# Cross-attention and a routed expert layer: routing per batch inside attention, one program per engine, tiles written out

### Which function is being tuned?

```python
x = x + xattn(_layernorm(x), ctx_1024, ...)           # clip(scores, -11, 11), softmax, @ Wo + bo
xf = _layernorm(x)
logits = xf @ Wg
top_vals, top_idx = jax.lax.top_k(logits, 2)
comb = einsum(one_hot(top_idx), softmax(top_vals)) * alpha
for e in range(8):
    hdn = _layernorm(xf, ln_w[e], ln_b[e])
    a = gelu(hdn @ fc1_w[e] + fc1_b[e])               # 256 -> 1024
    y = a @ fc2_w[e] + fc2_b[e]                       # 1024 -> 256
    out = out + y * comb[:, e:e + 1]
x = x + out
```

### Which lines change?

Routing is done batch by batch. The routing of batch b - 1 stands on VectorE between the units of batch b, its rank matmuls on TensorE, and its eight scatters on GpSimd. So that places are known before all tokens are counted, each expert has a region of 2,048 rows in DRAM, and a running count `filled` starts at the region's base; the regions are cleared during attention too. A tile's row offset comes from a table made at the end. Both blocks become one program for each engine, without a barrier; buffers are laid out so that attention's tensors lie where nothing of the experts is needed yet.

The weights are no longer scaled by the layer norm, so the bias matmuls (16 for each expert) are gone. Instead ScalarE applies the layer norm's weight and bias to the turned tile. The weights' split is spread: expert 0 in the last chain, experts 1 and 2 in and after the tail of attention, 3 and 4 after the routing, 5 to 7 within the first six tiles. The tile loop is written out, with rings of six input and three output rows.

```diff
-        with eng.Fori(0, (TILES - 2) // 2) as i:
-            pair(i, 3)
+        for t in range(TILES):
...
-            pool.wait_ge(places_done, 1)
-            for t in range(TT):
+        def scatter(b):
+            pool.wait_ge(placed, b + 1)
+            pool.wait_ge(gate_const, 4)
+            pool.wait_ge(rows_cleared[b], E * 16)
+            for t in range(NT):
                 for c in range(2):
-                    pool.indirect_dma_start(rows, bass.IndirectOffsetOnAxis(ap=place_u[:, c, t:t + 1], axis=0),
-                                            xf[:, t, :], None).then_inc(sorted_rows, 16)
+                    pool.indirect_dma_start(T["rows"], bass.IndirectOffsetOnAxis(ap=place_u[:, b, c, t:t + 1], axis=0),
+                                            xf[:, b * NT + t, :], None).then_inc(sorted_rows, 16)
...
+            if (m, j) == (5, 0):
+                route_top(b - 1)
...
+            if (m, j) == (7, 6):
+                route_rows(b - 1)
...
+        attn_hi(PAIRS - 1)
+        for i in range(PIECES):
+            W.hi(act, 1, i)
+        for k in range(KD):
+            gate_copy(LAST, k)
+        act.wait_ge(y_ready, out_no(LAST, OUT_TAIL, 1) + 1)
+        for i in range(PIECES):
+            W.hi(act, 2, i)
+        gap_of(LAST)
...
+        for i in range(1, PIECES):
+            W.lo(dve, 2, i)
+        for e, i in BEFORE:
+            W.lo(dve, e, i)
...
+    LATE = {0: [(5, 0), (5, 1)], 1: [(5, 2), (5, 3)], 2: [(6, 0), (6, 1)], 3: [(6, 2), (6, 3)], 4: [(7, 0), (7, 1)], 5: [(7, 2), (7, 3)]}
+    BEFORE = [(e, i) for e in range(3, 5) for i in range(PIECES)]
...
-                act.activation(xt_hi[:, parity].rearrange("p k n -> p (k n)"), ps[:, X_BANK + parity, 0:KD * P],
-                               ACT.Copy).then_inc(x_hi_done, 1)
+            for k in range(KD):
+                for dst in (x_whole, xt_hi):
+                    ins = act.activation(dst[:, parity, k], ps[:, X_BANK + parity, k * P:(k + 1) * P], ACT.Identity,
+                                         scale=now[:, n, KF + k:KF + k + 1], bias=now[:, n, KF + KD + k:KF + KD + k + 1])
+            ins.then_inc(x_hi_done, 1)
...
+        for t in range(TILES):
+            if t > 0:
+                y(t - 1)
+            split(t, 1)
+            if t + 3 < TILES:
+                load_owner(t + 3)
+                pick(t + 3)
+            if t + 2 < TILES:
+                x_lo(t + 2)
+            for e, i in LATE.get(t, []):
+                W.lo(dve, e, i)
+            if t + 1 < TILES:
+                split(t + 1, 0)
```

More of the change, by code:

```diff
@@ L53 @@
 ROW_W = D + 1 + E
-CLEARED = -(-TILES // B)
+REGION = B * N
+SPARE = TILES - 2 * TT
+PICKED = KF + 2 * KD
+STAGES = 4
+X_RING, Y_RING, NOW_RING = 6, 3, 3
 def w1_at(e, k, f, part=0):
@@ L88, in attention_block, with stage_of, __init__, source @@
-def attention_block(nc, A, T):
+def stage_of(e):
+    return e if e < STAGES else e % 2
+class Weights:
+    def __init__(self, A, T, sem):
+        self.fc1, self.fc2 = A["L0_ffn_fc1_w"], A["L0_ffn_fc2_w"]
+        self.raw = [T["w_even"], T["w_odd"]] + [T["space"][:, at:at + 4096].rearrange("p (a n) -> p a n", a=PIECES)
+                                                for at in (8192, 12288)]
+        self.w1, self.w2 = T["space"][:].bitcast(F16), T["w2"][:].bitcast(F16)
+        self.loaded = [[sem(f"w_loaded{b}{i}") for i in range(PIECES)] for b in range(STAGES)]
+        self.hi_done, self.lo_done = sem("e_w_hi"), sem("e_w_lo")
+    def source(self, e, i):
+        src = self.raw[stage_of(e)][:, i]
+        return src if i < KD else src.rearrange("p (f d) -> p f d", d=D)
+    def part(self, e, i, low):
+        if i < KD:
+            at = w1_at(e, i, 0, low)
+            return self.w1[:, at:at + F]
+        at = w2_at(e, (i - KD) * 4)
+        return self.w2[:, at:at + 4 * 2 * D].rearrange("p (f c d) -> p f c d", c=2, d=D)[:, :, low]
+    def load(self, eng, e, i):
+        if i < KD:
+            src = self.fc1.rearrange("e (k p) f -> e k p f", p=P)[e, i]
+        else:
+            src = self.fc2.rearrange("e (h f p) d -> e h p f d", p=P, h=2)[e, i - KD]
+        eng.dma_start(self.source(e, i), src).then_inc(self.loaded[stage_of(e)][i], 16)
+    def hi(self, act, e, i):
+        act.wait_ge(self.loaded[stage_of(e)][i], 16 * (1 if e < STAGES else (e - STAGES) // 2 + 2))
+        if e >= STAGES and i == 0:
+            act.wait_ge(self.lo_done, (2 + (e - STAGES) // 2 + 1) * PIECES)
+        act.activation(self.part(e, i, 0), self.source(e, i), ACT.Copy, scale=F_SCALE).then_inc(self.hi_done, 1)
+    def lo(self, dve, e, i):
+        dve.wait_ge(self.hi_done, e * PIECES + i + 1)
+        dve.scalar_tensor_tensor(out=self.part(e, i, 1), in0=self.source(e, i), scalar=F_SCALE, in1=self.part(e, i, 0),
+                                 op0=ALU.mult, op1=ALU.subtract).then_inc(self.lo_done, 1)
@@ new lines, in experts_part, with scratch, on_sync, weights @@
+def experts_part(nc, A, T, W, sem, sb, shared, out):
+    rows, acc, ident, vec_t, ps = T["rows"], T["acc"], T["ident"], T["vec_t"], T["ps"]
+    filled, region, xf = T["filled"], T["region"], T["xf"]
+    sorted_rows, ranks_read, acc_set, acc_cleared = (shared[n] for n in ("sorted_rows", "ranks_read", "acc_set", "acc_cleared"))
+    pick_all = sb("pick_all", [P, E, PICKED], F32)
+    now = sb("now", [P, NOW_RING, PICKED], F32)
+    tile_no, up_to = sb("tile_no", [P, TILES], F32), sb("up_to", [P, E, E], F32)
+    count_i, tiles_i = sb("count_i", [P, E], I32), sb("tiles_i", [P, E], I32)
+    counted, tiles_f, run_end = sb("counted", [P, E], F32), sb("tiles_f", [P, E], F32), sb("run_end", [P, E], F32)
+    owner_f, gone, row_f = sb("owner_f", [P, TILES], F32), sb("gone", [P, TILES], F32), sb("row_f", [P, TILES], F32)
+    owner, weights_at, rows_at = (sb(name, [P, TILES], I32) for name in ("owner", "weights_at", "rows_at"))
+    warm_gelu = sb("warm_gelu", [P, 1], F32)
+    def scratch(at, shape):
+        a, b = shape
+        return T["spare"][:, at:at + a * b].rearrange("p (a b) -> p a b", b=b)
+    passed, passed_tiles, scratch_e = scratch(0, (TILES, E)), scratch(TILES * E, (TILES, E)), scratch(2 * TILES * E, (E, E))
+    x_in = xf[:, 0:X_RING]
+    x_token = xf[:].bitcast(U32)[:, 0:X_RING, ID_AT:ID_AT + 1]
+    y_out = xf[:, X_RING:X_RING + Y_RING, 0:D]
+    xt_hi = xf[:, 9, 0:D].bitcast(F16).rearrange("p (s k n) -> p s k n", s=2, k=KD)
+    xt_lo = xf[:, 10, 0:D].bitcast(F16).rearrange("p (s k n) -> p s k n", s=2, k=KD)
+    x_whole = xf[:, 11:13, 0:D].rearrange("p s (k n) -> p s k n", k=KD)
+    old = T["x1"][:].rearrange("p t d -> p (t d)")
+    b2_all = old[:, 0:E * D]
+    hid_hi = old[:, 2048:3072].bitcast(F16).rearrange("p (s h c) -> p s h c", s=2, h=2)
+    hid_lo = old[:, 3072:4096].bitcast(F16).rearrange("p (s h c) -> p s h c", s=2, h=2)
+    hid = T["spare"][:, 0:1024].rearrange("p (h c) -> p h c", h=2)
+    H_BANKS = ((0, 1), (6, 7))
+    Y_BANK, X_BANK = 2, 4
+    b2_in, tile_const, table_chain, tile_chain = sem("b2_in"), sem("tile_const"), sem("table_chain"), sem("tile_chain")
+    owners_done, all_picked = sem("owners_done"), sem("all_picked")
+    row_loaded = [sem(f"row_loaded{i}") for i in range(X_RING)]
+    x_turned, x_hi_done, x_lo_done, picked = sem("x_turned"), sem("x_hi_done"), sem("x_lo_done"), sem("picked")
+    h_ready, gelu_done, hid_hi_done, hid_done, hid_used = (
+        sem("h_ready"), sem("gelu_done"), sem("hid_hi_done"), sem("hid_done"), sem("hid_used"))
+    y_half_done, y_sum_done, y_done, row_added, stored = (
+        sem("y_half_done"), sem("y_sum_done"), sem("y_done"), sem("row_added"), sem("stored"))
+    LATE = {0: [(5, 0), (5, 1)], 1: [(5, 2), (5, 3)], 2: [(6, 0), (6, 1)], 3: [(6, 2), (6, 3)], 4: [(7, 0), (7, 1)], 5: [(7, 2), (7, 3)]}
+    BEFORE = [(e, i) for e in range(3, 5) for i in range(PIECES)]
+    def on_sync(sp):
+        sp.wait_ge(acc_set, B * 16)
+        sp.dma_start(b2_all, A["L0_ffn_fc2_b"].rearrange("e d -> (e d)").partition_broadcast(P)).then_inc(b2_in, 16)
+        def weights(e, freed):
+            for i in range(PIECES):
+                sp.wait_ge(W.lo_done, freed * PIECES + i + 1)
+                W.load(sp, e, i)
+        def load(t):
+            if t >= X_RING:
+                sp.wait_ge(row_added, (t - X_RING + 1) * 16)
+            at = sp.value_load(rows_at[0:1, t:t + 1], min_val=0, max_val=E * REGION + (SPARE - 1) * P)
+            sp.dma_start(x_in[:, t % X_RING], rows[bass.ds(at, P), :]).then_inc(row_loaded[t % X_RING], 16)
+        weights(5, 1)
+        sp.wait_ge(owners_done, 3)
+        sp.wait_ge(shared["spare_cleared"], 16)
+        sp.wait_ge(sorted_rows, 2 * TT * 16)
+        for t in range(3):
+            load(t)
+        weights(6, 4)
+        for t in range(3, X_RING):
+            load(t)
+        weights(7, 5)
+        for t in range(X_RING, TILES):
+            load(t)
+        sp.wait_ge(row_added, TILES * 16)
+        sp.dma_start(out.rearrange("b n d -> (b n) d").rearrange("(p r) d -> p (r d)", p=P),
```

(262 more changed lines are left out.)

1892 lines of the change are left out of this document (865 added, 1027 removed).

### What does the profiler show before the change?

How to read it: one execution, slowest core, us unless ns; L and a number is a source line. 1 busy time by engine, 2 the same in 40 slices (tenths; PEclk the granted TensorE clock), 3 DMA queues, 4 the chain that set the end, 5 groups by cost and what they waited for, 6 DMA issues and landing times. The chain is left out here.

```text
span 1110.6 us, 33918 instructions
## 1 busy us (share of the span) xinstructions
PE 979.2 (88%) x13359; PEld 712.2 (64%) x13360; DVE 917.7 (83%) x1675; ACT 764.0 (69%) x1156; POOL 172.9 (16%) x166
## 2 busy tenths in 40 slices
PE   2788999999999999899999999976957999998993
PEld 1456667666667667566767667666955776776772
DVE  5799999999999999999999999976933666666662
ACT  2789898888888888888898898854532334344341
POOL 3020000021000012200000200001870222222221
PEclk9999999999999999999999999995557999999997
DMA  6300000300000020000040000045751222222223
GB/s 215 111 1 2 3 2 2 108 2 21 2 2 3 21 89 21 1 3 2 2 127 2 21 2 2 2 144 178 221 197 36 39 43 43 38 38 45 42 38 95
DMA packets 39776, 54.66 MB, mean 49 GB/s; under 512 B 2872, under 2 KB 35632, under 8 KB 39504
## 3 DMA queue, kind: packets, MB, share of 16 engines
q1 hardware_dynamic: 31840, 42.18, 12.1%
q0 software_dynamic: 7232, 9.60, 5.4%
q10 hardware_dynamic: 592, 1.24, 0.4%
HBM read 35.90 MB, written 19.21 MB: 50 GB/s over the span
## 5 line engine op out<-in xcount | busy, mean ns | idle before, releaser
L544 DVE SCALAR_TENSOR_TENSOR space<-space 128x1024 f16<-128x1024 f16 x256 | 314.5, 1231 | 13.4 <-ACT space L403 12.5
L403 ACT ACTIVATE space<-space 128x1024 f16<-128x1024 f32 x256 | 267.7, 1056 | 58.0 <-DVE space L539 57.3
L396 ACT ACTIVATE space<-ps 128x1024 f32<-128x1024 f32 x256 | 247.8, 1023 | 26.2 <-PE ps L771 26.1
L788 PE MATMUL ps<-vals,space 128*128 128x65 f16 x2048 | 200.4, 195 | 2.6 <-DVE space L544 2.6
L790 PE MATMUL ps<-vals_lo,space 128*128 128x64 f16 x2048 | 200.5, 193 | 0.0
L792 PE MATMUL ps<-vals_s,space 128*128 128x65 f16 x2048 | 200.0, 194 | 0.0
L1121 ACT ACTIVATE w_odd<-ps,b_now 128x128 f32<-128x128 f32 x312 | 89.2, 368 | 152.4 <-PE ps L1347 152.4
L788 PEld LDWEIGHTS ps<-vals,space 128*128 128x128 f16 x2048 | 187.3, 98 | 8.9 <-DVE space L544 3.7
L790 PEld LDWEIGHTS ps<-vals_lo,space 128*128 128x128 f16 x2048 | 186.7, 99 | 4.7
L792 PEld LDWEIGHTS ps<-vals_s,space 128*128 128x128 f16 x2048 | 186.7, 97 | 0.0
L539 DVE TENSOR_SCALAR space<-space 128x1024 f32<-128x1024 f32 x256 | 166.2, 684 | 10.9 <-ACT space L396 10.7
(11 more groups left out here) (203 smaller groups left out, 1843.0 us busy)
## 6 DMA issues: line engine op xcount, KB each, us to landing
w_even<-in_L_ffn_fc_w SPq DMA_DIRECT2D x12, 512.0 KB, 5.1
w_odd<-in_L_ffn_fc_w SPq DMA_DIRECT2D x12, 512.0 KB, 6.0
rows_by_expert<-blank SPq DMA_DIRECT2D x4, 1325.0 KB, 11.6
xf<-rows_by_expert SPq DMA_DIRECT2D x39, 132.5 KB, 2.1
w_even<-in_ctx SPq DMA_DIRECT2D x4, 1024.0 KB, 6.4
space<-in_L_ffn_fc_w SPq DMA_DIRECT2D x8, 512.0 KB, 6.9
w_even<-in_x SPq DMA_DIRECT2D x4, 512.0 KB, 7.3
space<-in_L_xattn_Wkv SPq DMA_DIRECT2D x2, 1024.0 KB, 13.1
```

Of the source, the lines that this page charges most:

```text
L396: act.activation(expo[:, u % E_RING], ps[:, bank:bank + 2, :].rearrange("p a b -> p (a b)"), ACT.Exp, scale=DH ** -0.5, bias=math.log(LO_S ...
L403: act.activation(p_hi[:, u % P_RING], expo[:, u % E_RING], ACT.Copy, scale=1 / LO_SCALE).then_inc(hi_done, 1)
L544: dve.scalar_tensor_tensor(out=p_lo[:, u % P_RING], in0=p_hi[:, u % P_RING], scalar=-LO_SCALE, in1=expo[:, u % E_RING], op0=ALU.mult, op1= ...
L788: pe.matmul(o_ps(h, n, OW), p_hi[:, slot, w], vals[:, parity, st, h, 0:OW], start=st == 0 and n == 0, stop=False, skip_group_check=True)
```

### What were the times without the change?

| what | before |
| --- | --- |
| time, median of 3 (lowest to highest) | 1113.87 us (1109.9 to 1116.0) |
| time of the profiled execution, its span | 1112.32 us, 1110.6 us |
| granted TensorE clock, mean | 0.945 |
| TensorE matmul busy | 979.2 us (88%) |
| VectorE busy | 917.7 us (83%) |
| ScalarE busy | 764.0 us (69%) |
| GpSimd busy | 172.9 us (16%) |

### What did the forecast say?

The serial scatter, 55.1 us, was taken to bound the stretch between attention and first tile. Gains 41 + 7 + 21, losses 9 + 6: 54 us less than 1113.87, with some chance of faster tiles 1057 us; range 1030 to 1084 us.

### Did it help?

Faster: a run takes 5.3% less time than it did.

The changed kernel takes 1054.8 us (median of 4 runs, 1053.58 to 1056.3) against 1114.29 us of the kernel before beside it: a ratio of 0.9465, 95% interval 0.9437 to 0.9493. The profiled execution has a span of 1054.2 us (before 1110.6), so the two traces have 56.4 us between them. TensorE is busy 928.2 us (before 979.2), VectorE 902.8, ScalarE 804.9, GpSimd 173.0.

The account below looks back on a forecast made before the run.

Parts of the forecast that it names:

- The scatter: Between last attention chain and first expert tile: eight of 32 GpSimd scatters stay, 55.1 us falls to 14, about 41 gained.
- The places known 7 us earlier: After the last chain: routing four token tiles instead of sixteen, no barrier, conversions in pauses bring row places some 7 us earlier.
- The loop: Tile loop: written out, the issue gap goes; 39 tiles at about 5.9 instead of 6.45 us, 21 us gained.
- The late conversions: First six tiles: late weight conversions of three experts crowd them, about 6 us lost.
- Attention 9 us longer: Attention: three batches routed where VectorE is busy 288.70 of 300 us; small operations hardly fit pauses, 9 us lost.
- The end as it was: After the last tile, taken as ending at 1092.46 us: the end stays unchanged.
- The rival of the slower side: Tile loop bound by TensorE, ScalarE, VectorE chain: 8 us tiles lose 60, attention loses 15, about 1140 us; chance slower 0.04.
- the extra activations ahead of each tile: ScalarE in the tile loop: two extra activations ahead of each tile fit into its 39.95 busy of 100 us.

### Why was the prediction right?

The main cause of the measured 59.5 us is the one forecast: routing per batch takes 24 of GpSimd's 32 serial scatters off the stretch between attention and the first tile. With all 32 scatters put back behind attention, the changed kernel took 1083.49 instead of 1054.8 us: 28.7 of the 59.5 us. The second cause, forecast too, is the tile loop: with the loop alone written out, the kernel before took 1098.36 instead of 1115.65 us. That the sum came so near, 54 us forecast and 56.4 between the two traces, is partly luck: the places brought 3.4 us less than forecast, the tiles 3.1 and the end 2.5 us more. The parts:

- **The scatter, forecast 41 us.** Right in size: from 55.1 to 13.2 us. But the forecast laid the whole stretch on the scatter and priced the dropped bias sums at nothing, and that was only half the matter. With 24 scatters simply left out of the kernel before, it took 1093.99 us, 21.7 less, and its first tile waited for the bias sums on TensorE, which ended at 819.95 us, 24 us after the scatters; VectorE's conversions ended at 816.3 us, close before them. So the full 41 us came only because the change also drops the bias sums and moves conversions into attention and the tiles, which the sum did not count on. What these two bring is argued from where they end; no run took either out alone.
- **The places known 7 us earlier.** 3.6 us came: the last batch's first scatter starts 31.1 us after the last normalisation, where it was 34.7. Batch 2's eight scatters stood ahead of the last batch's gate root (the reciprocal square root in the layer norm ahead of the gate) in GpSimd's program and held it up by 5.4 us. With all scatters put behind attention, and so none ahead of the root, it is 27.4 us, the 7 us of the forecast. With only the root put ahead of batch 2's scatters the stretch from attention to the first tile fell by 3.7 us; the rest of the 5.4 was lost as the root then ran beside VectorE's conversions.
- **The loop, forecast 21 us gained and 6 lost.** 18.1 us came in all. Two tiles fell from 12.90 to 11.79 us (28 tiles of the steady part in 165.0 us), and TensorE is now busy 99.6 of 100 us. The late conversions cost only 1.9 us: the first six tiles take 6.21 us each instead of 5.89. The kernel before with only its loop written out needs 239.6 us for the tiles, the changed one 239.8: 11.98 us for two tiles, but no late conversions.
- **Attention 9 us longer.** 8.8 us, the right size for a reason only half right. The part with the routing of three batches cost 4.8 us in the trace of the changed kernel (the lag behind the kernel before grows from 0.3 us at the first chain to 5.0 at the 31st). The two runs that change nothing in the first 31 chains give 3.4 us (root put ahead) and 2.1 us (expert 0's conversions cut out), so the cost is 2 to 5 us, and no run took the routing out by itself. The other 3.8 us came in the last chain, where the forecast had taken the conversions as put into pauses: with expert 0's conversions cut out the step from chain 31 to 32 took 17.61 instead of 21.30 us.
- **The end as it was.** 2.5 us came from there. The forecast also took the result at 1092.46 us for the last; that is the last but one, and the last ends at 1094.75. In the kernel before, its accumulation started 3.5 us after that, queued behind the previous one on GpSimd; in the changed kernel it starts 0.8 us after the last result.

The rival of the slower side, tiles bound by the chain TensorE, ScalarE and VectorE at 8 us, did not come: a tile takes 5.89 us. ScalarE took the extra activations ahead of each tile (three more, four where one stood, and not the two of the forecast; 62.35 us busy of 100, before 39.95), and from 870 to 1020 us the trace shows no wait of TensorE for it.

### What carries over to other kernels?

A stretch in which one engine ends last may hold two more serial jobs that end just before it: look at when each of them would end by itself before pricing the removal of the longest, and remove all of them together. Spreading a serial GpSimd job over earlier stages is worth its whole length only if it doesn't get ahead of something on the path in that engine's program order. On an engine that is 96% busy, "pauses" are what the trace shows as idle on the path, not what an average leaves: three conversions of 1.2 us each that stood ahead of the last chain's end made it 3.7 us longer, their full time.

### What did the runs show of the hardware?

An indirect DMA of 128 rows occupies GpSimd for 0.96 us alone (the changed kernel with all 32 scatters behind attention has 22 in a row of that length after the last conversion, which ends at about 795 us), and often for 1.96, 3.16 or 4.36 us while VectorE converts weights back to back. Timeline of the kernel before with its loop written out, GpSimd, then the conversions on VectorE at that time, then GpSimd after they have ended:

```profile
786.75 4.36 POOL L1061 DMA_INDIRECT rows_by_expert<-xf,place_u  x1 [0.30 <-issue]
791.41 4.36 POOL L1061 DMA_INDIRECT rows_by_expert<-xf,place_u  x1 [0.30 <-issue]
...
787.93 2.35 DVE L1158 SCALAR_TENSOR_TENSOR w<-space,w 128x1024 f16<-128x1024 f32 x2
790.20 2.47 DVE L1158 SCALAR_TENSOR_TENSOR space<-space,lnw_all 128x1024 f16<-128x1024 f32 x2
...
821.00 0.96 POOL L1061 DMA_INDIRECT rows_by_expert<-xf,place_u  x1 [0.30 <-issue]
```

The steps between these durations are 1.0 to 1.2 us, about one conversion (two in 2.35 to 2.47 us). Four issues of 4.36 us in a row, between one of 3.16 and one of 3.22, made this run's scatter of 32 end at 838.4 us, where the kernel before, with the same instructions there, ended at 833.0, with single issues of 0.96 us among the longer ones. Why the same instructions came out so unlike in two executions stays open.

The Trainium skill, on the page "SBUF — State Buffer" in the section "SBUF: two separate sides", says that the port pair that VectorE and GpSimd share is "an exclusive lock, not a bandwidth split", held for a whole instruction, and that it also binds a VectorE operation with two SBUF inputs, against a GpSimd operation that reads SBUF. The steps of about one conversion agree with that on GpSimd's side; VectorE's conversions keep their 1.2 us, so no wait of VectorE shows. No run here took the conversions away from beside the scatters to show it alone.

At the turn of the loop TensorE stood idle for about 1.05 us per pair of tiles in the kernel before, and a pair became 0.92 us faster when only the loop was written out, with about 0.5 us of the gap left. The Trainium skill, on the page "Runtime: NRT & Kernel Launch" in the section "Instruction fetch mechanics", says that a taken branch out of the window that was fetched ahead waits for a DMA fetch. The DMA queues of the kernel before show no packets on an instruction queue from 900 to 1000 us, so this trace does not show such a fetch; where in the gap the time goes was not tried.
